# Two attention blocks: four pieces of the first output projection moved up among the last transposes

## The diff under test

In steps 32 and 33 the piece of head pair 0 and then that of pair 1 of output tile 0 (step 32) and of tile 1 (step 33) are issued at the two places where other steps have score tiles. The block behind the last `mix` items keeps pair 2 of both tiles there, and all else as it was.

```diff
                     if s < STEPS:
                         scores(s, 0)
+                    else:
+                        project_out(s - STEPS, [0])
                     turn_item(c, 1)
...
                     if s < STEPS:
                         scores(s, 1)
+                    else:
+                        project_out(s - STEPS, [1])
                     turn_item(c, 3)
...
                 if not last:
                     project(b, STEPS + LAG, PAIRS, Q + 1)
                 for m in range(2):
-                    project_out(m, range(PAIRS - 1))
+                    project_out(m, range(2, PAIRS - 1))
                 if not last:
                     project(b, STEPS + LAG + 1, PAIRS, Q + 2)
                 for m in range(2):
                     project_out(m, [PAIRS - 1])
```

## What the kernel has to compute

```
n   = group_norm(x, 32 groups) * w + b
qkv = einsum('dc,bchw->bdhw', qkv_w, n).reshape(B, 8 heads, 3*64, 32, 32)
q, k, v = split(qkv, 3, axis=2)
attn = softmax(einsum('bnchw,bncyx->bnhwyx', q, k) / sqrt(512))   # over 1024 keys
o = einsum('bnhwyx,bncyx->bnchw', attn, v)                         # 512 channels again
o = einsum('dc,bchw->bdhw', out_w, o) + out_b
x1 = o + x                                                         # input of the second block
```

## Baseline

| | |
|---|---|
| time, median of 3 runs | 3463.52 us (3462.18 to 3464.51) |
| the profiled execution | 3465.01 us, span 3463.1 us |
| PE (matmul) busy | 3382.0 us, 98% |
| DVE busy | 2067.4 us, 60% |
| ACT busy | 1845.7 us, 53% |
| POOL busy | 1087.8 us, 31% |
| transposes L806 | 4096, idle before them 44.9 us, of it 39.3 until pt_lo |
| granted TensorE clock, mean | 0.993 |

### Profiler output for the unedited kernel

One profiled execution on the slowest core, in us unless ns is written; L12 is line 12 of the kernel. 1 busy time (PEld: TensorE's weight loads), 2 busy tenths in 40 slices (PEclk: granted clock), 3 DMA queues, 4 the chain that ended last, 5 costly groups with the idle time before them and its releaser, 6 DMA issues. The chain is left out here.

```text
span 3463.1 us, 58902 instructions
## 1 busy us (share of the span) xinstructions
PE 3382.0 (98%) x22656; PEld 3059.2 (88%) x22656; DVE 2067.4 (60%) x3485; ACT 1845.7 (53%) x3537; POOL 1087.8 (31%) x980
## 2 busy tenths in 40 slices
PE   8999999999999999999999999999999999999999
PEld 6898898898898899889889889889998999989998
DVE  3786687487487578578658748743443434434332
ACT  2687588488488478568758848832222222222221
POOL 2345245145145334434524514512020220202210
PEclk8999999999999999999999999999999999999999
DMA  8433432532533433433343253331111211122101
GB/s 329 113 96 92 134 93 71 159 97 80 158 77 104 135 89 95 116 116 97 89 137 94 71 159 92 96 110 49 61 47 64 74 49 62 45 66 74 49 25 37
DMA packets 198582, 329.07 MB, mean 95 GB/s; under 512 B 23072, under 2 KB 154272, under 8 KB 196256
## 3 DMA queue, kind: packets, MB, share of 16 engines
q1 hardware_dynamic: 198304, 325.30, 31.9%
HBM read 178.41 MB, written 46.14 MB: 65 GB/s over the span
## 5 line engine op out<-in xcount | busy, mean ns | idle before, releaser
L1136 POOL TENSOR_SCALAR probs<-probs,inverse 128x1024 f32<-128x1024 f32 x512 | 576.2, 1127 | 1081.5 <-DVE inverse L1051 1081.4
L1055 DVE TENSOR_TENSOR pt_lo<-turn,pt_hi 128x512 fp32r<-128x512 f32 x1024 | 700.2, 685 | 88.7 <-ACT pt_hi L943 66.6
L943 ACT ACTIVATE pt_hi<-turn 128x512 fp32r<-128x512 f32 x1024 | 611.9, 598 | 144.6 <-PE turn L806 126.6
L935 ACT ACTIVATE probs<-slot,neg_max 128x1024 f32<-128x1024 f32 x512 | 570.0, 1113 | 196.0 <-DVE neg_max L1045 195.7
L806 PE MATMUL turn<-tables,probs 128*128 128x128 f32 x4096 | 620.7, 274 | 44.9 <-DVE pt_lo L1055 39.3
L1045 DVE TENSOR_REDUCE neg_max<-slot 128x1 f32<-128x1024 f32 x512 | 619.3, 1211 | 4.0 <-PE slot L790 2.3
L806 PEld LDWEIGHTS turn<-tables,probs 128*128 128x128 f32 x4096 | 488.2, 141 | 131.0 <-POOL probs L1136 42.2
L822 PE MATMUL mix<-pt_hi,vt 128*128 128x256 f32 x2048 | 495.6, 323 | 3.5 <-DVE pt_lo L1055 2.4
L822 PE MATMUL mix<-pt_lo,vt 128*128 128x256 f32 x2048 | 411.5, 282 | 0.0
L1639 POOL TENSOR_SCALAR probs<-probs,inverse 128x1024 f32<-128x1024 f32 x64 | 72.0, 1125 | 921.8 <-DVE inverse L1558 921.8
L822 PEld LDWEIGHTS mix<-pt_hi,vt 128*128 128x128 f32 x2048 | 310.6, 192 | 6.8 <-DVE pt_lo L1055 4.2
(11 more groups left out here) (158 smaller groups left out, 6765.9 us busy)
## 6 DMA issues: line engine op xcount, KB each, us to landing
q_both<-stage SPq DMA_DIRECT2D x496, 128.0 KB, 2.4
x_in<-x SPq DMA_DIRECT2D x120, 512.0 KB, 3.9
w_b<-w_split_dram SPq DMA_DIRECT2D x64, 512.0 KB, 3.9
w_a<-w_split_dram SPq DMA_DIRECT2D x64, 512.0 KB, 4.8
k_both<-stage SPq DMA_DIRECT2D x256, 64.0 KB, 2.0
probs<-x SPq DMA_DIRECT2D x32, 512.0 KB, 5.3
x<-probs SPq DMA_DIRECT2D x32, 512.0 KB, 5.6
y<-x SPq DMA_DIRECT2D x32, 512.0 KB, 3.9
```

The lines of the kernel that those rows point to most:

```text
L935: nc.scalar.activation(probs[:, k, :], slot[:, r.slot(("S", i, e)), :], ACT.Exp, bias=neg_max[:, k:k + 1], accum_out=total[:, k:k + 1]).th ...
L943: nc.scalar.activation(pt_hi[:, a], turn[:, a % 2], ACT.Copy).then_inc(turn_hi, 1)
L1055: nc.vector.tensor_tensor(pt_lo[:, a], turn[:, a % 2], f(pt_hi[:, a]), ALU.subtract).then_inc(turn_lo, 1)
L1136: nc.gpsimd.tensor_scalar(probs[:, k, :], probs[:, k, :], inverse[:, k:k + 1], 1.0, ALU.mult, ALU.mult).then_inc(probs_ready, 1)
```

## Timing with the edit

New time over old: 1.0097, so slower.

| | before | after |
|---|---|---|
| time, median | 3464.02 us (4 runs, 3462.18 to 3465.19) | 3495.52 us (4 runs, 3492.90 to 3499.94) |
| ratio | | 1.0097, 95% interval 1.0085 to 1.0109 |
| span of the profiled execution | 3463.1 us | 3498.1 us |
| granted TensorE clock, mean | 0.993 | 0.987 |

The kernel became 31.5 us slower; 3478 us was forecast. The profiled execution after is the slowest of the four (3499.94 us), so its sums come out a few us above the medians.

The account below looks back on a forecast made before the run. TensorE was taken to bound the first layer nearly throughout, but the chain from item Q to set each image's end: 16.8 - 1.3 = +15.5, rounded down to +14.5 us, giving 3478 us, range 3463 to 3488.

Parts of the forecast that it names:

- The gaps among the last transposes can be filled, for 1.35 us per image: Last two steps of each image: moved pieces cover about 0.95 us of TensorE gaps and 0.4 us of the last mix's wait.
- Item Q late means residual loads, copies, item Q+2, add and slot late: Image tail: three pieces ahead of query item Q start it 3.2 us later, delaying SyncE's loads, ScalarE's copy and VectorE's add.
- That chain keeps its 19.6 us, and costs 1.8 us in the first image, 3.2 in the third: Item Q to free slot, 19.6 us, moves late whole: third image loses up to 3.2 us, the first about 1.8.
- its sum of +15.5: Whole kernel: 2.4 us lost in each of seven images, 1.3 us gained in the last, 16.8 - 1.3.

## Review

### Why the direction was right and the size wrong

**The main cause.** The change costs 31.5 us since three of the four moved pieces stand ahead of query item Q (a projection for the next image), whose copy starts a chain of DMAs; at its end VectorE handles item Q+2 before the residual add that frees a slot for TensorE. With nothing but that add moved ahead of the item, the changed kernel took 3462.0 us instead of 3495.5. The loss has two parts: TensorE waits for the slot, 29.2 us more than before in the profile, and in six of seven images the matmuls behind the pause then run in part at half clock, which costs 13.5 us more; the filled gaps give back about 11. With 14 matmuls that nobody reads put into each pause, the third tiles ran at full clock in six images and the kernel took 3478.5 us, 17 us less; 12 of these are the faster matmuls, and 3 are a shorter pause whose reason stays open.

**The gaps among the last transposes can be filled, for 1.35 us per image.** Right as far as TensorE itself goes: 1.4 us per image were gained up to item Q+2 of the next image. But not all of it shows when the slot comes in time: with the add moved ahead in both kernels the pieces brought 3.8 us, not 10.8, as the next image's value weights then came too late (6.1 us of waits in seven images, 2.3 without the pieces).

**Item Q late means residual loads, copies, item Q+2, add and slot late.** Right in mechanism. Item Q came 3.0 us later behind the fourth output tile of the image before (255.6 us and 252.6, mean of six), where 3.2 was forecast. With the same four pieces put behind item Q the time was 3463.7 us, unchanged; with the residual loads cut to an eighth, the changed kernel took 3457.7 us and the pause was 0.6 to 1.5 us instead of 3.8 to 4.9.

The Trainium skill, "TensorE: Matmul & The Clock Gate", section "Architectural detail: the array is 16× 32×32, not 1× 128×128", says that ScalarE's and VectorE's instruction queues are strictly first in, first out. The trace agrees: in the third image VectorE sat idle for 8.12 us before item Q+2, the last 3.4 of them after the add's output tile was ready (915.4), and the add ran at once when the item was done. With the add put first, it began 13.5 us behind item Q, which would be 915.5 here.

**That chain keeps its 19.6 us, and costs 1.8 us in the first image, 3.2 in the third.** The spread over the images was wrong. The stretch from item Q to the third tile was 19.55 us in the first image (335.46 to 355.01) and 18.60 in the third (901.92 to 920.52), so the first lost more: its pause grew from 0.18 to 4.85 us, the third's from 0.62 to 3.90. In sum it was 3 us short: the added pauses are 29.2 us in the profile, less 1.35 x 7, so 19.7 us in seven images where the prediction had 16.8. It had also rounded its sum of +15.5 down to +14.5 us without a reason.

**The step that failed: an idle microsecond was priced as one microsecond.** The prediction summed only how late the third tile would start (2.4 us for each of seven images, less 1.3) and let it run at its old speed. It itself implied a pause of 3 to 5 us where there had been 0.2, and TensorE had not been idle for so long in this stage before. The granted clock fell to 0.50 in or just behind that pause, in six of seven images; the tile's 24 matmuls took up to 8.43 us instead of 5.57. The missing term is 13.5 us in the profile, and with it the forecast of +14.5 us becomes +28. The rest to +31.5 is a late slot priced too low: by the profile it costs 18.4 us (19.7 less the last image's 1.35). The kernel with the filled pause came out at +14.4 us, as near to the forecast as that only by luck, since its pauses were 3 us shorter.

The Trainium skill, "TensorE: Matmul & The Clock Gate", section "Part 1: The HAM clock gate (the "warmup" mystery)", under "Wait — 56ns, not 53.3ns?", gives matmuls at the low clock a distance of 427 ns for 512 columns. The trace agrees: 0.43 us.

### What to carry to other kernels

When work is moved up into the gaps of a bound engine, ask what that engine starts behind it: a projection, a copy, a load that others wait for. It must not become later; put the fill behind it, or free the in-order queue at the chain's end of anything that waits for a DMA. The fill put there cost nothing in this kernel, but gained nothing either. And a pause of some 4 us on TensorE may have to be priced twice: by its length, and by the matmuls at half clock that followed it here in six of seven images.

### What was not expected of the hardware

- The clock does not follow the length of the pause alone. Idle for 3.60 us before image 4's tile it stayed at 1.00, and the tile took 5.62 us; after 4.12 us in image 6 it was at 0.50, and the tile took 8.30 us, more than after the 4.76 us of image 2. With the first image's pause filled but for 2.11 us it fell as well (7.20 us), just after the tile had begun; with 1.41 us left in the second image it did not (5.62 us). So such a loss varies from image to image; that it varies from run to run too is not shown, with one profile of the changed kernel.
- Filler matmuls made the kernel 17 us faster though nobody reads their results; 12 us of it are the clock.
- The removal of one wait showed the next: with the slot in time, the next image's value weights, for which the profiles of both kernels show no wait, held TensorE for up to 1.6 us.
